# Rebuilding the setup of a fused post-norm block: load order, engine of the weight sums, column halves of the ternary weights

### What is the reference?

```python
# x: 4096 tokens x 512; W, delta_W: 512x512; W_syn: 2048x512; W_out: 512x2048
x = layernorm(x + x @ (W + delta_W).T)                  # LN1
z = x @ ternary(W_syn).T + b_syn                        # 4096 x 2048
thresh = top_k(z, 204)[..., -1:]
hidden = where(z >= thresh, relu(z), 0)
v = layernorm(x + hidden @ ternary(W_out).T + b_out, gamma, beta)   # LN2
y = layernorm(x + v)                                    # LN3
# ternary(W): s = mean|W|; clip(round(W / s), -1, 1) * s
```

### What does the change do?

W, dW and the first x are loaded ahead of W_syn, and b_out, gamma and beta last. W + dW + identity, its scaling with row sums, and its centring are done on VectorE. The sums of the bias come from a copy with 16 values on each partition and one small matmul, together with the sum of |W_syn|; the bound on the bias is its norm in place of its maximum. The ternary W_syn is made in column halves (four pieces of the first half, then four of the second), and the first half of mm2 waits for the first four alone; the low half of tile 0 is made between the halves and that of tile 1 behind them. The number of non-zero weights is counted over 256 of the 2048 columns in one instruction. The four sums of |W_out| are split between steps -1 and 0, and GpSimd scales the three vectors in step 2. The small declarations are left out of the diff.

```diff
@@ -228,19 +230,20 @@
                 wait(sp, u_ready, 2 * pair - 2)
                 sp.dma_start(xT_sb[:, j, :, :], xT_v[:, :, pair * 2 * P:(pair + 1) * 2 * P]).then_inc(x_loaded[j], 16)
 
-            for k in range(KD):
-                sp.dma_start(syn_in[k], syn_v[:, k, :]).then_inc(syn_loaded[k], 16)
             sp.dma_start(weff[:, :, :], wT.rearrange("(k p) n -> p k n", p=P)).then_inc(weff_loaded, 16)
             sp.dma_start(dw_in, dwT.rearrange("(k p) n -> p k n", p=P)).then_inc(weff_loaded, 16)
             load(0)
+            for k in range(KD):
+                sp.dma_start(syn_in[k], syn_v[:, k, :]).then_inc(syn_loaded[k], 16)
+            sp.dma_start(b_in[:, :], b_syn.rearrange("(p a) -> p a", p=P)).then_inc(b_loaded, 16)
             sp.dma_start(bias_z[:, :], b_syn.rearrange("(a n) -> a n", a=1).broadcast_to([P, N]))\
                 .then_inc(bsyn_loaded, 16)
-            for k, src in enumerate((b_out, gamma, beta)):
-                sp.dma_start(vecs[:, k, :], src.rearrange("(a n) -> a n", a=1).broadcast_to([P, D])).then_inc(vec_loaded, 16)
             load(1)
             for k in range(KD):
                 dst = out_in[k].rearrange("p (c d) -> p c d", d=D)
                 sp.dma_start(dst, outw_v[:, QB * k:QB * (k + 1), :]).then_inc(out_loaded[k], 16)
+            for k, src in enumerate((b_out, gamma, beta)):
+                sp.dma_start(vecs[:, k, :], src.rearrange("(a n) -> a n", a=1).broadcast_to([P, D])).then_inc(vec_loaded, 16)
 
             def transpose_x(t):
                 j = t % 2
@@ -298,25 +301,21 @@
                             pattern=[[-1, P]], channel_multiplier=1).then_inc(consts_made, 1)
             pool.wait_ge(consts_made, 1)
 
-
-            pool.wait_ge(weff_loaded, 32)
-            for k in range(KD):
-                g.tensor_tensor(weff[:, k, :], weff[:, k, :], dw_in[:, k, :], ALU.add).then_inc(pool_setup, 1)
-            for k in range(KD):
-                pool.wait_ge(pool_setup, made + k + 1)
-                g.tensor_tensor(weff[:, k, k * P:(k + 1) * P], weff[:, k, k * P:(k + 1) * P], ident, ALU.add)\
-                    .then_inc(weff_added, 1)
-            pool.wait_ge(weff_summed, KD)
-            g.tensor_scalar(wmean[:, :], wsum[:, :], -1.0 / D, None, ALU.mult).then_inc(wmean_made, 1)
-            pool.wait_ge(vec_loaded, 48)
-            g.tensor_scalar(vecs[:, :, :], vecs[:, :, :], X_SCALE, None, ALU.mult).then_inc(vecs_made, 1)
+            def bias_norm():
+
+                pool.wait_ge(b_norm2, 1)
+                g.tensor_tensor(sc[:, 3:4], sc[:, 16:17], cst[:, 3:4], ALU.pow).then_inc(b_norm, 1)
+
+            def scale_vecs():
+                pool.wait_ge(vec_loaded, 48)
+                g.tensor_scalar(vecs[:, :, :], vecs[:, :, :], X_SCALE, None, ALU.mult).then_inc(vecs_made, 1)
 
             def sigma():
 
                 pool.wait_ge(sigma_var, 1)
                 g.tensor_tensor(start[:, 0:1], sc[:, 14:15], cst[:, 3:4], ALU.pow).then_inc(sigma_step, 1)
                 pool.wait_ge(sigma_step, 1)
-                g.tensor_scalar(start[:, 1:2], start[:, 0:1], SPREAD, bmv[:, 0:1], ALU.mult, ALU.add).then_inc(sigma_step, 1)
+                g.tensor_scalar(start[:, 1:2], start[:, 0:1], SPREAD, sc[:, 18:19], ALU.mult, ALU.add).then_inc(sigma_step, 1)
                 g.tensor_scalar(start[:, 2:3], start[:, 0:1], -SLOPE, None, ALU.mult).then_inc(sigma_step, 1)
                 pool.wait_ge(sigma_step, 3)
 
@@ -392,6 +391,8 @@
                 pool.wait_ge(update_step, last)
 
             for s in range(FIRST, LAST + 1):
+                if s == -1:
+                    bias_norm()
                 if s == 0:
                     sigma()
                 if 1 <= s <= TILES + ROUNDS - 2:
@@ -401,6 +402,8 @@
                 if live(s + A_LN1) or live(s - L_LN2) or live(s - L_OUT):
                     scales(s)
                 l, d = s + 1 - L_MM3, s + 1 - L_LN2
+                if s == 2:
+                    scale_vecs()
                 if live(s - L_SEL):
                     pool.wait_ge(h_made, s - L_SEL + 1)
                 if live(l):
@@ -420,26 +423,18 @@
                 act.wait_ge(syn_loaded[k], 16)
                 wait(act, abs_summed, k - 1)
                 a_.activation(junk[:, k % 2, :], syn_in[k], ACT.Abs, accum_out=psyn[:, k:k + 1]).then_inc(abs_summed, 1)
-            for k in range(KD):
-                act.wait_ge(weff_added, k + 1)
-                a_.activation(weff[:, k, :], weff[:, k, :], ACT.Identity, scale=U_SCALE, accum_out=wsum[:, k:k + 1])\
-                    .then_inc(weff_summed, 1)
-            act.wait_ge(wmean_made, 1)
-            for k in range(KD):
-                a_.activation(weff[:, k, :], weff[:, k, :], ACT.Identity, bias=wmean[:, k:k + 1]).then_inc(weff_made, 1)
-
             def sum_out(k):
                 act.wait_ge(out_loaded[k], 16)
-                act.wait_ge(nnz_summed, KD)
+                act.wait_ge(nnz_summed, 1)
                 act.wait_ge(abs_summed, KD + k - 1)
                 a_.activation(junk[:, k % 2, :], out_in[k], ACT.Abs, accum_out=pout[:, k:k + 1]).then_inc(abs_summed, 1)
 
-            def sum_nnz(k):
-                act.wait_ge(t_syn_made, k + 1)
+            def sum_nnz():
+
+                act.wait_ge(t_syn_made, KD)
                 act.wait_ge(abs_summed, KD)
-                wait(act, nnz_summed, k - 1)
-                a_.activation(junk[:, k % 2, :], t_syn[:, k, :], ACT.Square, accum_out=nsyn[:, k:k + 1])\
-                    .then_inc(nnz_summed, 1)
+                a_.activation(junk[:, 0, 0:KD * NZ].rearrange("p (k n) -> p k n", k=KD), t_syn[:, :, 0:NZ], ACT.Square,
+                              accum_out=nsyn[:, :]).then_inc(nnz_summed, 1)
 
             def square1(s, t):
                 act.wait_ge(u_ready, t + 1)
@@ -522,10 +517,10 @@
                 if live(f):
                     hi_h(f)
                 if s == -1:
-                    for k in range(KD):
-                        sum_nnz(k)
-                    for k in range(KD):
-                        sum_out(k)
+                    sum_nnz()
+                if s in (-1, 0):
+                    sum_out(2 * s + 2)
+                    sum_out(2 * s + 3)
                 if live(m):
                     count(m, 0)
                 if live(n + A_LN1):
@@ -547,39 +542,72 @@
 
             def ternary(dst, src, hi, lo, done, k):
                 wait(dve, done, k)
-                link(v.tensor_scalar(neg, src, lo, None, ALU.is_lt))
-                v.scalar_tensor_tensor(dst, src, hi, neg, ALU.is_gt, ALU.subtract).then_inc(done, 1)
+                part_neg = neg[:, 0:src.shape[-1]]
+                link(v.tensor_scalar(part_neg, src, lo, None, ALU.is_lt))
+                v.scalar_tensor_tensor(dst, src, hi, part_neg, ALU.is_gt, ALU.subtract).then_inc(done, 1)
+
+            def first_weights():
+
+                dve.wait_ge(weff_loaded, 32)
+                link(v.tensor_tensor(weff[:, :, :], weff[:, :, :], dw_in, ALU.add))
+                dve.wait_ge(consts_made, 1)
+                for k in range(KD):
+                    at = weff[:, k, k * P:(k + 1) * P]
+                    v.tensor_tensor(at, at, ident, ALU.add).then_inc(setup_step, 1)
+                nstep[0] += KD
+                dve.wait_ge(setup_step, nstep[0])
+                for k in range(KD):
+                    v.tensor_scalar(weff[:, k, :], weff[:, k, :], U_SCALE, None, ALU.mult, ALU.add,
+                                    accum_out=wsum[:, k:k + 1]).then_inc(setup_step, 1)
+                nstep[0] += KD
+                dve.wait_ge(setup_step, nstep[0])
+                link(v.tensor_scalar(wmean[:, :], wsum[:, :], -1.0 / D, None, ALU.mult))
+                for k in range(KD):
+                    v.tensor_scalar(weff[:, k, :], weff[:, k, :], wmean[:, k:k + 1], None, ALU.add).then_inc(weff_made, 1)
+
+            def first_sums():
+                dve.wait_ge(b_loaded, 16)
+                v.tensor_reduce(part[:, 1:2], b_in[:, :], AX, ALU.add).then_inc(setup_step, 1)
+                nstep[0] += 1
+                link(v.tensor_tensor(b_sq[:, :], b_in[:, :], b_in[:, :], ALU.mult))
+                link(v.tensor_reduce(part[:, 2:3], b_sq[:, :], AX, ALU.add))
+                dve.wait_ge(abs_summed, KD)
+                v.tensor_reduce(part[:, 0:1], psyn[:, :], AX, ALU.add).then_inc(part_summed, 1)
+                dve.wait_ge(sums_ready, 1)
+                link(v.tensor_scalar(sc[:, 0:1], o_ps[0][:, 0:1], 1.0 / (N * D), None, ALU.mult))
+                link(v.tensor_scalar(sc[:, 1:2], sc[:, 0:1], 1e-8, 0.5, ALU.add, ALU.mult))
+                link(v.tensor_scalar(sc[:, 2:3], sc[:, 1:2], -1.0, None, ALU.mult))
+                v.tensor_copy(sc[:, 16:17], o_ps[0][:, 2:3]).then_inc(b_norm2, 1)
+                link(v.tensor_scalar(sc[:, 17:18], o_ps[0][:, 1:2], 1.0 / N, None, ALU.mult))
 
             def scaling():
 
-                dve.wait_ge(bsyn_loaded, 16)
```

(74 more changed lines are left out.)

### Where does the old version spend its time?

How to read it: one execution, slowest core, us unless ns; L and a number is a source line. 1 busy time by engine, 2 the same in 40 slices (tenths; PEclk the granted TensorE clock), 3 DMA queues, 4 the chain that set the end, 5 groups by cost and what they waited for, 6 DMA issues and landing times.

```text
span 714.1 us, 8153 instructions
## 1 busy us (share of the span) xinstructions
PE 586.6 (82%) x2374; PEld 255.9 (36%) x2374; DVE 534.7 (75%) x618; ACT 538.3 (75%) x677; POOL 357.1 (50%) x729
## 2 busy tenths in 40 slices
PE   0065888799999999999999999999999988444443
PEld 0022333344444444444444444444444433111111
DVE  1726275588888888888888888888888898666651
ACT  5229547768899899999899998999989988864322
POOL 0820253234555565555555555555555555555541
PEclk9999899799999999999999999999999999777766
DMA  9911111444646455554445554545444453333330
GB/s 346 380 41 41 48 31 42 88 74 76 124 92 121 91 120 92 115 99 109 102 106 113 94 118 90 119 88 118 90 89 90 89 90 84 80 73 59 74 88 30
DMA packets 184336, 71.61 MB, mean 100 GB/s; under 512 B 167904, under 2 KB 176096, under 8 KB 183648
## 3 DMA queue, kind: packets, MB, share of 16 engines
q1 hardware_dynamic: 184288, 71.06, 44.8%
HBM read 20.71 MB, written 8.39 MB: 41 GB/s over the span
## 4 chain that ended last, share of the span: by engine, by line
POOL 24%; issue 21%; PE 15%; DMA 5%; DVE 4%; ACT 2%; DVEq 1%; POOLq 0%; ACTq 0%
PE o_ps L762 6%; POOL nmean L329 6%; DMA hT<-hh 5%; PE o_ps L768 5%; POOL b L341 4%; POOL x1b L346 3%; PE z_ps L752 3%; POOL rs L338 3%; DVE z_sb L663 2%; ACT hh L505 2%; POOL x1g L350 2%; PE u_ps L738 2%; POOL dev L365 1%; POOL tmp L370 1%; POOL t_col L384 1%
## 5 line engine op out<-in xcount | busy, mean ns | idle before, releaser
L481 ACT ACTIVATE junk<-z_sb,t_col 128x2048 f16<-128x2048 f32 x128 | 254.8, 1992 | 43.1 <-POOL t_col L384 43.1
L752 PE MATMUL z_ps<-t_syn,xhT 128*128 128x512 f16 x1024 | 226.2, 379 | 0.6 <-issue 0.6
L762 PE MATMUL o_ps<-t_out,hT 128*128 128x512 f16 x512 | 126.5, 404 | 54.0 <-DMA hT<-hh 54.0
L738 PE MATMUL u_ps<-weff,xT_sb 128*128 128x512 f32 x256 | 129.0, 650 | 38.4 <-ACT weff L429 21.1
L346 POOL TENSOR_TENSOR x1b<-x1s,vecs 128x512 f32<-128x512 f32 x32 | 40.7, 1271 | 233.2 <-DVE z_sb L663 233.2
L752 PEld LDWEIGHTS z_ps<-t_syn,xhT 128*128 128x128 f16 x1024 | 100.0, 98 | 131.4 <-issue 18.1
L629 DVE SCALAR_TENSOR_TENSOR z_sb<-z_ps,sc,bias_z 128x1024 f32<-128x1024 f32 x64 | 81.6, 1278 | 56.1 <-PE z_ps L752 56.1
L768 PE MATMUL o_ps<-t_out,hT 128*128 128x512 f16 x512 | 115.8, 379 | 0.7 <-DMA hT<-hh 0.7
L663 DVE SCALAR_TENSOR_TENSOR z_sb<-z_sb,thr 128x2048 f32<-128x2048 f32 x32 | 75.3, 2352 | 28.2 <-DVE flag L642 25.8
L762 PEld LDWEIGHTS o_ps<-t_out,hT 128*128 128x128 f16 x512 | 52.0, 103 | 122.6 <-DMA hT<-hh 56.0
L599 DVE TENSOR_TENSOR hh<-z_sb,hh 128x2048 f16<-128x2048 f32 x32 | 85.3, 2665 | 3.2 <-ACT hh L505 3.2
(11 more groups left out here) (106 smaller groups left out, 531.7 us busy)
## 6 DMA issues: line engine op xcount, KB each, us to landing
xT_sb<-in_xT SPq DMA_DIRECT2D x16, 512.0 KB, 4.8
out_y<-y_sb SPq DMA_DIRECT2D x32, 256.0 KB, 2.4
z_sb<-in_w_synT SPq DMA_DIRECT2D x4, 1024.0 KB, 8.0
z_sb<-in_w_outT SPq DMA_DIRECT2D x2, 1024.0 KB, 14.7
hh<-in_w_outT SPq DMA_DIRECT2D x2, 1024.0 KB, 14.3
weff<-in_wT SPq DMA_DIRECT2D x1, 1024.0 KB, 13.4
w_sb<-in_dwT SPq DMA_DIRECT2D x1, 1024.0 KB, 15.6
bias_z<-in_b_syn SPq DMA_DIRECT2D x1, 1024.0 KB, 14.0
```

The source lines that it names most:

```text
L481: a_.activation(junk[:, done[0] % 2, :], z_sb[:, t % ZS, :], ACT.Sign, bias=bias, scale=-1.0, accum_out=signs[:, t % CS:t % CS + 1]).then_ ...
L738: last = mm(u_ps[:, :], xT_sb[:, j, k, (t % 2) * P:(t % 2 + 1) * P], weff[:, k, :], start=k == 0, stop=k == KD - 1)
L752: last = mm(z_ps[:, c, b * BANK:(b + 1) * BANK], xhT[:, j, h * KD + k, :], t_syn[:, k, n0:n0 + BANK], start=k == 0 and h == 0, stop=k == K ...
L762: mm(o_ps[t % OS][:, :], hT[:, j, 0, c, :], t_out[:, c, :], start=c == 0, stop=False)
```

### How fast was the old version?

| | before |
|---|---|
| time, median of 3 | 716.71 us |
| profiled execution, time / span | 715.85 / 714.1 us |
| TensorE busy | 586.6 us (82%) |
| VectorE busy | 534.7 us (75%) |
| ScalarE busy | 538.3 us (75%) |
| GpSimd busy | 357.1 us (50%) |
| first mm1 starts | 37.14 us |
| first mm2 starts | 58.09 us |
| first count of signs starts | 74.01 us |

### Did it help?

The edit saved 2.5% of the run time.

The change took the kernel from 716.27 us to 697.71 us (medians of four executions each; ratio 0.9748, interval 0.9705 to 0.9792): 18.6 us less. The executions of the kernel after spread more than those of before: 693.50, 697.38, 698.04 and 703.11 us, against 715.74 to 717.73. The execution that was profiled is the 703.11 us one, so its span (701.3 us) is only 12.8 us shorter than that of before (714.1). What the traces show is read as the ledger of that one execution.

A forecast was written before the change was run, and what follows sets the result against it. The prediction took the fill, the first 75 us, as a chain of waits bound by no one engine. Of 20 us saved at step 0's mm1 and 16 at the first count, it took 18: 716.7 - 18 = 698.7 us, range 693 to 705.

The forecast's parts named there:

- First mm1 20 us sooner, near 17 us: Pipeline fill: W and dW land at about 9 us, VectorE readies the summed weights near 17, first mm1 20 us sooner.
- The price is a later W_syn: Fill: W_syn's last piece comes near 20 us, |W_syn| is summed at 22, ternary runs from near 25 to near 41.
- 4 us that land in a gap of step 2: GpSimd's scaling of the three vectors, 4 us, was said to land in a gap of step 2.
- The early matmuls: Fill: first mm2 near 40 us, guess near 51, mm1 of step 0 near 54, with no term for slow matmuls.
- The count behind two sums of |W_out|: Step 0: first count of signs, behind two sums of |W_out|, near 58 us in place of 74.01, 16 us sooner.
- The first guess fits behind mm2: Fill: scaling and first guess fit behind the first mm2, which starts near 40 us; the guess is there near 51.
- The long wait of ScalarE for GpSimd's scales in step 1 stays: Step 1: the wait for GpSimd's scales, 8.8 us at most, stays because VectorE's ternary W_out still runs beside it.
- should reach the end nearly whole: Steps after the fill: engines do what they did, so the saving before the first count of signs nearly all remains.
- 18 us as the middle: Whole kernel: a saving of 18 us, taken between 16 and 20, giving 716.7 - 18 = 698.7 us.
- The other side: First guess from 256 columns misses on one tile; VectorE's general search adds some 115 us, about 815; slower: chance 0.03.

### Why was the prediction right, and which of its terms were off?

The prediction was 699 us (693 to 705) and the time is 697.71. Its mechanism holds: W and dW landed early, the first mm1 came 20 us sooner, and much of what the start saved reached the end. Several of its steps were off, and its closeness is in part luck.

- **Main cause.** The early start of the summed weights, with GpSimd's scaling of three vectors moved out of its way, is the gain. In the kernel before, TensorE's first matmuls waited for the weights W + dW: GpSimd could begin the adds at 19.14 us, behind the load of the 4 MB of W_syn, and the first mm1 started at 37.14 us. With W and dW loaded first and all passes over them on VectorE it started at 16.62 us. For that to reach the end, GpSimd had also to be free: it scaled three vectors ahead of the first tile's LayerNorm scales, harmlessly before, but right in the way once the first mm1 was early. Load order and VectorE alone gave 707.65 us against 715.09 (7.4 us); with the scaling of the vectors moved into step 2 as well, 701.04 against 715.72 (14.7 us). The whole change with only that scaling put back took 708.37 us, 7.4 us under before where the change gives 18.6. All of the change but the early weights gave nothing (715.83 against 715.09, ratio 1.0001). The load order alone, with the adds still on GpSimd, gave 6.0 us (709.07 against 715.09); how much of the rest needs VectorE was not tried with the vectors moved as well.
- **First mm1 20 us sooner, near 17 us: right.** 16.62 us in place of 37.14, with adds 2.29, identity 0.90, scaling with sums about 2.5 and centring 1.68 us.
- **The price is a later W_syn: right in size, and off the path.** |W_syn| was summed at 22.6 us, the ternary started at 24.15 and ended at 41.5 us, where 22, 25 and 41 were said. TensorE came to mm2 only at 43.01: the prediction let the ternary weights decide when mm2 starts (near 40), while it was three mm1, each behind the LayerNorm of the one before, that TensorE had to get through first.
- **What the prediction left unsaid.** It gave the scaling of the vectors as 4 us that land in a gap of step 2, and took the LayerNorm of the first tile as free to follow. The first half holds (83.33 to 87.45 us, a gap of GpSimd; one VectorE pass beside it took 2.35 us and not 0.69). That the move was a large part of the gain (7.3 us when added, 11.2 us when taken away) was not seen, because in the profile before the scaling cost nothing: it ran from 34.46 us, while TensorE came to the first mm1. In the traces the first guess moved by 5.9 and 5.3 us in these two comparisons; the rest of the 11.2 us is not explained. So the time came out, but a condition of it stood in no term of the sum.
- **The early matmuls had no term.** The prediction put the first mm2 near 40 us, the guess near 51, the mm1 of step 0 near 54 and the first count near 58; they came at 43.01, 53.04, 56.68 and 61.10. TensorE had been idle for 2.5, 4.3 and 6.5 us ahead of them, before for 2.8, 2.8 and 8.3, so the length of a gap alone does not tell which pace follows; what more does is not settled. With extra matmuls in those gaps they took 3.67 us each, and the time was still 699.45 us: mm2 then waited 3.1 us for the transposed tile and ran its first half at a granted clock of 0.50 behind that gap, the guess came only 2.0 us sooner, and the lead of that trace fell from 19.7 us at tile 2 to 15.0 at the end, of which 2.5 us are waits for transposed tiles in the steady part and the rest is open.
- **The count behind two sums of |W_out|: right, and harmless.** It started 4.4 us behind the mm1 of step 0, and in the kernel whose sums all stay in step -1, 0.4 us behind it (58.68 and 59.10). The first tile's update and the LayerNorm behind it were still done 2 us before TensorE was through with mm2 and took its next mm1 at 70.22 us, and the lead at tile 1 is 15.6 us, that of mm2.
- **The first guess fits behind mm2: right, and its chain got 1.8 us shorter.** From the total of the non-zero weights on TensorE to the guess, 4.9 us before (65.00 to 69.94) and 3.1 after (49.91 to 53.04), as four passes of moments (2.46 us) are gone and a few passes of about 0.2 us each have come. Column halves, 256 columns and the bias copy show nothing else: without them and with the moments kept, the first mm2 starts at 43.18 us.
- **The long wait of ScalarE for GpSimd's scales in step 1 stays: right.** It was 8.8 us before and is 8.76 after.
- **The saving "should reach the end nearly whole": nearly.** In the profiled execution the lead was 15.6 us at tiles 1 to 3, 14.4 at tile 4, 14.1 at tile 16 and 12.7 at the end. Of the last 1.4 us a part is in the run-out, where the first halves of the last seven mm3, each behind idle time of TensorE, took 37.3 us together against 36.1 before. The median gain is 18.6 us; this execution, the slowest of four, keeps less of it. That its clock is the lowest (0.924 on average; the others 0.934, 0.936 and 0.941, for 697.38, 698.04 and 693.50 us) fits the same cause, but was only read off, not tried.
- **Luck.** The prediction took 18 us as the middle between 20 at the mm1 of step 0 and 16 at the first count of signs. In the trace these leads were 16.9 and 12.9 us, the count was off the path, and 12.7 us were left at the end. The median gain of 18.6 us is more than any of these, so that it lies within 1 us of 18 is not owed to the steps of the sum.
- **The other side, a first guess from 256 columns that misses.** No tile went to the general search: the trace has no instruction of it, and the top-8 instruction ran 32 times in both.

The Trainium skill bears on the slow passes: "SBUF — State Buffer", section "Who interferes with whom", states that VectorE and GpSimd share one pair of ports, and that a VectorE pass in a two-port mode or with two inputs in SBUF and a GpSimd pass that reads SBUF can't hold it together: the later one stands still until the other is through. The traces agree: with only load order and VectorE changed, one VectorE pass beside GpSimd's scaling of the vectors took 5.02 us and not 1.29, and a GpSimd power of three columns beside VectorE's ternary took 3.61 us and not 0.88.

"TensorE: Matmul & The Clock Gate", section "What's actually happening", of the Trainium skill states that an idle TensorE is put to 1.2 GHz and a busy one to 2.4. The traces agree for the second to fourth mm1 of the kernel after: 6.3 to 6.7 us behind idle time, 3.67 us when kept busy. In the kernel before the third mm1 took 3.67 us at a granted clock of 1.00 behind 2.8 us of idle time, so a short gap does not always bring the lower level. For the first mm1 the granted clock reads 1.00 while it takes 6.21 us; the two disagree there, and which is right is open.

### What carries over to other kernels?

Before pulling a chain forward, list what each engine does in program order between its old and its new time: work that filled a gap can be the next thing in the way, and a profile shows it as free. Here one 4 us scaling on GpSimd, off the path before, was worth 7.3 us of an 18.6 us gain when it was moved away, and the early start alone brought 7.4. Price matmuls behind waits from rows at the low clock, and when several pieces of setup are cut at once, look for the one that the last engine waits for: halves, fewer squares and a smaller bias sum together made a difference of 2.7 us, inside the intervals.

### What did the runs show of the hardware that was not expected?

- A GpSimd instruction of 3 columns can take several times as long when VectorE works through large tiles beside it: a power of 128x3 took 0.85 to 0.93 us otherwise, 1.3 to 2.0 us beside VectorE's ternary, and 3.61 us at worst.
- Matmuls of ones with unused results, put in gaps of 2.5 to 6.5 us, brought the granted clock of the second mm1 from 0.54 to 1.00 (6.73 to 3.67 us). That moved the guess by 2.0 us and the median by nothing that can be told, 699.45 against 697.71 us.
- The kernel after spreads over 9.6 us between its four executions (693.50 to 703.11), where the kernel before spread over 2.0 us beside it, and over 6.5 us in 13 executions of a later comparison. An early first mm1 alone does not bring this: the kernels with load order and VectorE only, and with the vectors moved as well, spread over 2.7 and 2.8 us. One profile of it can still miss the median gain by a third (12.8 us against 18.6).
